# First tile of a fused perceiver kernel: its attention in an order of its own, over two more PSUM banks

**Profiler page.** One profiled execution on the slowest core, in us unless ns is written; L12 is line 12 of the kernel. 1 busy time (PEld: TensorE's weight loads), 2 busy tenths in 40 slices (PEclk: granted clock), 3 DMA queues, 4 the chain that ended last, 5 costly groups with the idle time before them and its releaser, 6 DMA issues.

```text
span 2971.1 us, 60285 instructions
## 1 busy us (share of the span) xinstructions
PE 2851.0 (96%) x23679; PEld 2313.4 (78%) x23723; DVE 1973.6 (66%) x5695; ACT 1818.5 (61%) x4740; POOL 564.6 (19%) x619
## 2 busy tenths in 40 slices
PE   7899999999999999999999999999999999998883
PEld 6778888888888888888888888888888888865462
DVE  3455766776666676767666676667666677667595
ACT  4466666666676666666676666666667666654141
POOL 0011111111011111111111111111111111111274
PEclk9999999999999999999999999999999999999997
DMA  7301211111101111111101111111100111003188
GB/s 252 98 21 67 71 45 44 41 39 36 36 8 40 39 39 38 38 38 38 33 10 33 37 37 37 37 38 38 33 19 23 37 37 37 21 21 104 40 145 231
DMA packets 127963, 154.15 MB, mean 52 GB/s; under 512 B 16041, under 2 KB 117735, under 8 KB 126880
## 3 DMA queue, kind: packets, MB, share of 16 engines
q1 hardware_dynamic: 111168, 133.53, 14.2%
q0 software_dynamic: 15360, 12.57, 2.8%
q10 hardware_dynamic: 1152, 4.19, 0.3%
HBM read 129.31 MB, written 49.91 MB: 60 GB/s over the span
## 4 chain that ended last, share of the span: by engine, by line
PE 89%; DVE 3%; POOL 2%; DMA 2%; issue 2%; ACT 1%; SPq 0%; POOLq 0%; DVEq 0%
PE psS L687 25%; PE psW L687 19%; PE psC L687 12%; PE psB L687 10%; PE psD L687 9%; PE psW L778 5%; PE psD L959 4%; PE psC L839 1%; PE psB L839 1%; PE psB L710 1%; POOL out_x L1372 1%; PE psC L710 1%; DMA out_x<-wv,wq 1%; POOL out_odd L1372 1%; POOL expert_in L1347 1%
## 5 line engine op out<-in xcount | busy, mean ns | idle before, releaser
L687 PE MATMUL psW<-prTA,cx 128*128 128x256 f32 x2048 | 491.5, 383 | 0.7 <-ACT prTA L1080 0.7
L687 PE MATMUL psS<-cxT,qk 128*128 128x256 f32 x2016 | 485.0, 384 | 0.0
L687 PEld LDWEIGHTS psW<-prTA,cx 128*128 128x128 f32 x2048 | 377.4, 190 | 62.8 <-issue 16.6
L687 PEld LDWEIGHTS psS<-cxT,qk 128*128 128x128 f32 x2016 | 364.2, 191 | 45.0 <-issue 0.5
L1458 DVE TENSOR_REDUCE smA<-psS 128x2 f32<-128x512 f32 x252 | 174.3, 692 | 301.8 <-PE psS L687 298.9
L1305 POOL TENSOR_TENSOR stB<-stB,neg_half 128x1 f32<-128x1 f32 x128 | 70.7, 553 | 1594.1 <-DVE stB L1433 1293.8
L1106 ACT ACTIVATE prA<-psS,smA 128x256 f32<-128x256 f32 x504 | 234.3, 470 | 187.9 <-DVE smA L1458 178.4
L1209 ACT ACTIVATE prD<-prD,smD 128x256 f32<-128x256 f32 x504 | 249.6, 498 | 26.2 <-DVE smD L1652 26.2
L1113 ACT ACTIVATE prA<-prA,smA 128x256 f32<-128x256 f32 x512 | 231.0, 502 | 12.2 <-DVE smA L1469 9.3
L1652 DVE CUSTOM_DVE_ANT_0 prD<-psD,mask_add 128x256 f32<-128x256 f32 x504 | 185.2, 419 | 62.3 <-issue 62.3
L1080 ACT ACTIVATE prTA<-psW 128x512 f32<-128x512 f32 x258 | 153.3, 594 | 96.1 <-PE psW L778 88.3
(11 more groups left out here) (328 smaller groups left out, 6056.8 us busy)
## 6 DMA issues: line engine op xcount, KB each, us to landing
cx<-in_ctx SPq DMA_DIRECT2D x32, 512.0 KB
cxT<-in_ctxT SPq DMA_DIRECT2D x64, 256.0 KB
cxD<-in_ctx SPq DMA_DIRECT2D x32, 512.0 KB, 4.1
cxTD<-in_ctxT SPq DMA_DIRECT2D x64, 256.0 KB, 4.7
expert_in<-in_c_empty_rows SPq DMA_DIRECT2D x32, 289.0 KB, 8.5
mask<-in_mask SPq DMA_DIRECT2D x64, 128.0 KB, 2.7
wq<-expert_in SPq DMA_DIRECT2D x17, 289.0 KB, 3.2
out_odd<-in_c_zero_rows SPq DMA_DIRECT2D x17, 256.0 KB
```

Source lines behind the costliest of these rows:

```text
L687: return pe.matmul(out, lhsT, rhs, start=first, stop=last, **kw)
```

**Starting point.**

| | us |
|---|---|
| median of the runs | 2968.77 |
| the profiled execution: own time / span | 2973.2 / 2971.1 |
| PE busy, share of the span | 2851.0, 96% |
| 64 small products, start and length | 1.48, 5.99 |
| first `a_xt` starts (the chain: wkT landed) | 10.13 |
| first tile: scores of unit 0 start | 22.40 |
| first tile: transposes of unit 0 start | 31.29 |
| first tile: scores of units 4, 5, 6, 7 start | 44.73, 50.68, 55.54, 60.40 |
| first tile: `a_v.0`, `a_z.7`, `a_v.1`, `a_y` start | 69.44, 71.39, 74.07, 76.02 |
| second tile: `a_xt` starts | 80.35 |
| issue to landing of the last raw weight (prTC, issued at 9.43) | 10.4 |

**Computes.**

```python
x = x + _L0_xattn_ref(_layernorm(x, axis=-1), ctx_1024, Wq, Wk, Wv, Wo)   # x: (64, 64, 256), ctx: (64, 256, 256)
...
q = (x @ Wq).reshape(B, N, 16, 64)
k = (context @ Wk).reshape(B, M, 16, 64)
v = (context @ Wv).reshape(B, M, 16, 64)
attn = softmax(einsum('bihd,bjhd->bhij', q, k) * 64 ** -0.5)
out = einsum('bhij,bjhd->bihd', attn, v).reshape(B, N, 1024) @ Wo
...
def weight_quant(w):                       # two 256 x 1024 weights of the feed-forward layer
    scale = 1.0 / jnp.clip(jnp.mean(jnp.abs(w)), EPS_Q, None)
    return jnp.clip(jnp.round(w * scale), -1, 1) / scale
```

**Change tried.** The first tile gets lists of its own, which run before the loop; the loop leaves its stages out. In the lists a unit's transposes stand between the mixed context of two units before and the next scores. For this tile the mixed context goes to the two banks of psC in turn; transposes wait for the copy of the last transposes instead of the copy of the mixed context. VectorE does one of the four weight sums after each of units 0 to 3 instead of two after units 0 and 1, and quantises after `a_n` instead of after `a_s`. The weight means move from unit 3 to unit 4. The small products at the start are 88 instead of 64, and 24 more stand before the transposes of unit 0.

```diff
+TENSOR_OPENING = listed("""
+    0:a_xt 0:a_q 0:a_qp.0.0 0:a_qp.1.0 0:a_qp.0.1 0:a_qp.1.1 0:a_s.0 0:a_s.1 0:a_tr.0 0:a_s.2 0:a_z.0 0:a_tr.1
+    0:a_s.3 0:a_z.1 0:a_tr.2 0:a_s.4 0:a_z.2 0:a_tr.3 0:a_s.5 0:a_z.3 0:a_tr.4 0:a_s.6 0:a_z.4 0:a_tr.5 0:a_s.7
+    0:a_z.5 0:a_tr.6 0:a_v.0 0:a_tr.7 0:a_z.6 0:a_z.7 0:a_v.1 0:a_y
+""")
+
+SCALAR_OPENING = listed("""
+    0:a_xt 0:a_q 0:a_qp.0.0 0:a_qp.1.0 0:a_qp.0.1 0:a_qp.1.1 0:a_s.0 0:a_n.0 0:a_s.1 0:a_tr.0 0:a_n.1 0:a_s.2
+    0:a_tr.1 0:a_n.2 0:a_z.0 0:a_s.3 0:a_tr.2 0:a_n.3 0:a_z.1 0:a_s.4 0:a_tr.3 0:a_n.4 0:a_z.2 0:a_s.5 0:a_tr.4
+    0:a_n.5 0:a_z.3 0:a_s.6 0:a_tr.5 0:a_n.6 0:a_z.4 0:a_s.7 0:a_tr.6 0:a_n.7 0:a_z.5 0:a_tr.7 0:a_z.6 0:a_v.0
+    0:a_z.7 0:a_v.1
+""")
+
+VECTOR_OPENING = listed("""
+    0:a_ln 0:a_nx 0:a_q 0:a_qp.0.0 0:a_qp.1.0 0:a_qp.0.1 0:a_qp.1.1 0:a_s.0 0:a_n.0 0:a_s.1 0:a_n.1 0:a_s.2
+    0:a_n.2 0:a_s.3 0:a_n.3 0:a_s.4 0:a_n.4 0:a_s.5 0:a_n.5 0:a_s.6 0:a_n.6 0:a_s.7 0:a_n.7
+""")
...
+        def mixed_bank(t, u):
+            return psC[:, u % 2, :] if t.c == 0 else psW[:]
...
-                    if tile.exists and tile.c < TILES:
+                    if tile.exists and tile.c < TILES and (tile.c or (0, name, args) not in opening):
                         stages[name](tile, *args)
...
+            for _, name, args in opening:
+                stages[name](Tile(0), *args)
...
-            for _ in range(64):
+            for _ in range(88):
                 mm(psB[:, 0, 0:P], onesb[:], onesb[:], True, True)
...
-                if t.c == 0 and u == 3:
+                if t.c == 0 and u == 4:
                     weight_means()
 
             def a_tr(t, u):
+                if t.c == 0 and u == 0:
+                    for _ in range(24):
+                        mm(psD[:, 1, 0:P], onesb[:], onesb[:], True, True)
                 pe.wait_ge(probs.sem, probs.at(t, u))
                 if u == 0:
                     pe.wait_ge(mapped_odd.sem, mapped_odd.at(t, 2))
-                if u:
+                elif t.c == 0:
+                    pe.wait_ge(probsT.sem, probsT.at(t, u - 1))
+                else:
                     pe.wait_ge(mixed.sem, mixed.at(t, u - 1))
...
             def a_z(t, u):
                 pe.wait_ge(probsT.sem, probsT.at(t, u))
+                if t.c == 0 and u == 0:
+                    pe.wait_ge(mapped_even.sem, mapped_even.at(t, 3))
+                    pe.wait_ge(mapped_odd.sem, mapped_odd.at(t, 3))
+                if t.c == 0 and u >= 2:
+                    pe.wait_ge(mixed.sem, mixed.at(t, u - 2))
...
-                        ins = mm(psW[:, c * 2 * P:(c + 1) * 2 * P], cx[...], prTA[:, u % 2, kc, :], kc == 0, kc == KC - 1)
+                        ins = mm(mixed_bank(t, u)[:, c * 2 * P:(c + 1) * 2 * P], cx[...], prTA[:, u % 2, kc, :], kc == 0, kc == KC - 1)
...
-            def sum_weights(half):
+            def sum_weights(n):
+                half, k = n // 2, n % 2
                 dve.wait_ge(s_raw, 16 * len(raw_loads))
-                for k, w in enumerate((up_raw, down_raw)):
-                    dve.tensor_reduce(wsum[:, half, k:k + 1], w[half], AX.X, ALU.add,
-                                      apply_absolute_value=True).then_inc(s_setup_dve, 1)
+                dve.tensor_reduce(wsum[:, half, k:k + 1], (up_raw, down_raw)[k][half], AX.X, ALU.add,
+                                  apply_absolute_value=True).then_inc(s_setup_dve, 1)
...
             def a_s(t, u):
-                if t.c == 0 and u < 2:
+                if t.c == 0 and u < 4:
                     sum_weights(u)
-                if t.c == 0 and u == 3:
+                if t.c == 0 and u == 4:
                     weight_scales()
-                if t.c == 0 and u >= 4:
-                    quantise_weights(u - 4)
 
             def a_n(t, u):
                 dve.wait_ge(exp_done.sem, exp_done.at(t, u))
                 dve.reciprocal(smA[:, u % 2, 2, :], smA[:, u % 2, 1, :]).then_inc(inv_sum.sem, 1)
+                if t.c == 0 and u >= 4:
+                    quantise_weights(u - 4)
```

More of the change, by code:

```diff
@@ L549, in added, with run @@
             return 16 * KC * (E // ADDERS + 1 if e.c == E - 1 else e.c // ADDERS + 1)
-        def run(eng, order, finish, stages, extra=None, late=None):
+        def run(eng, opening, order, finish, stages, extra=None, late=None):
             def body(t):
@@ L656, in traffic @@
                         sp.dma_start(out_odd[bass.ts(n, CAP), :], a["c_zero_rows"]).then_inc(s_tables, 16)
-            run(sp, [], [], {}, traffic)
+            run(sp, [], [], [], {}, traffic)
             for p in range(2):
@@ L784, in a_z @@
                 pe.wait_ge(probsT.sem, probsT.at(t, u))
+                if t.c == 0 and u == 0:
[3 more added lines that the diff above has]
+                    pe.wait_ge(mixed.sem, mixed.at(t, u - 2))
                 for c in range(DC):
                     for kc in range(KC):
-                        ins = mm(psW[:, c * 2 * P:(c + 1) * 2 * P], cx[:, t.par, b * KC + kc, c * P:(c + 1) * P],
+                        ins = mm(mixed_bank(t, u)[:, c * 2 * P:(c + 1) * 2 * P], cx[:, t.par, b * KC + kc, c * P:(c + 1) * P],
                                  prTA[:, u % 2, kc, :], kc == 0, kc == KC - 1)
@@ L1045, in warm @@
                     mm(bank, identb[:], up_w[:, 0, 0:512], True, True)
-            run(pe, TENSOR_ORDER, TENSOR_FINISH, {k: v for k, v in locals().items() if k in STAGE_NAMES}, late=late)
+            run(pe, TENSOR_OPENING, TENSOR_ORDER, TENSOR_FINISH, {k: v for k, v in locals().items() if k in STAGE_NAMES}, late=late)
             def expert_turn(e):
@@ L1125, in a_z @@
                 copy(qk[:, :, b, 4 * quarter:4 * quarter + 4, :],
-                     psW[:].rearrange("p (c h s) -> p c h s", c=DC, h=4)).then_inc(mixed.sem, 1)
+                     mixed_bank(t, u).rearrange("p (c h s) -> p c h s", c=DC, h=4)).then_inc(mixed.sem, 1)
             def a_v(t, half):
@@ L1254, in m_gu @@
                 act.activation(gl[:, 0, :], psC[:, 1, 0:E], ACT.Exp, scale=-1.0).then_inc(route.sem, 1)
-            run(act, SCALAR_ORDER, SCALAR_FINISH, {k: v for k, v in locals().items() if k in STAGE_NAMES}, late=late)
+            run(act, SCALAR_OPENING, SCALAR_ORDER, SCALAR_FINISH, {k: v for k, v in locals().items() if k in STAGE_NAMES}, late=late)
             def expert_turn(e):
@@ L1350, in m_put @@
                     ).then_inc(scattered[t.par], 16)
-            run(pool, GPSIMD_ORDER, GPSIMD_FINISH, {k: v for k, v in locals().items() if k in STAGE_NAMES})
+            run(pool, [], GPSIMD_ORDER, GPSIMD_FINISH, {k: v for k, v in locals().items() if k in STAGE_NAMES})
             for p in range(2):
@@ L1786, in m_put @@
                 dve.tensor_tensor(put[:, p, :], rt[:, 7, :], rt[:, 3, :], ALU.add).then_inc(route.sem, 1)
-            run(dve, VECTOR_ORDER, VECTOR_FINISH, {k: v for k, v in locals().items() if k in STAGE_NAMES}, late=late)
+            run(dve, VECTOR_OPENING, VECTOR_ORDER, VECTOR_FINISH, {k: v for k, v in locals().items() if k in STAGE_NAMES}, late=late)
             def expert_weights(e):
```

**Forecast.** One tile's serial chain bounds the start: from 19.5 us, 33.8 (units) + 2.25 + 0.5 + 4.0 + 3.7 + 0.8 + 1.25 puts the second tile near 66 us, 14.3 less; forecast 2954.5 us, range 2950 to 2960.

**Outcome.** New time over old: 0.995, so faster.

The changed kernel takes 2955.74 us, median of five runs (2950.19 to 2957.55), against 2968.77 us before (2968.63 to 2973.06 over five runs of that kernel). The ratio is 0.995, with a 95% interval of 0.9939 to 0.9961: between 11.6 and 18.1 us less. The profiled execution took 2950.19 us, with a span of 2948.4.

A forecast was written before the change was run, and what follows sets the result against it.

The forecast's parts named there:

- The q projection runs at full clock: Start of first tile: with 88 small products TensorE works until 9.7 us, so the projection takes 2.8 us instead of 6.3.
- Unit 0 gains 2.9 us: First tile: reciprocal behind one weight sum; 24 products, 2.25 us, bound transposes at 6.0 us after scores, not 8.9.
- The products also bridge the idle time: Unit 0: the 24 products fill TensorE's idle time before the second half-clock stretch, where scores and mixed context lost 2.4 us.
- A unit costs 4.25 us: First tile, TensorE: scores 1.9, mixed context 1.9, transposes 0.45 with two banks; 6 to 7 us gained in units 2 to 7.
- nearly a tie: First tile's units: VectorE with quantisation about 4.4 us against TensorE's 4.25; ScalarE some 3.2.
- hide the addition: End of first tile: late products, 1.25 us, cover the addition of 0.43 us before the second tile.
- The gain at the second tile carries to the end: After the second tile's first transpose TensorE is busy almost throughout, so the first tile's gain, 14.3 us, should carry through.
- the clock's gain: Start of first tile: q projection at full clock, so unit 0's scores start near 19.5 us instead of 22.4.
- the eight units: First tile: TensorE work of 33.8 us for the units, at 4.25 us each, counted forward from 19.5 us.

**Why the prediction was right, and where its terms were not.**

The forecast was 2954.5 us, within 2950 to 2960; measured were 2955.74. It said that the first tile is a serial chain, that a gain there carries to the end, and that the second tile would start near 66 us instead of 80.35, 14.3 us less. It started at 63.98, 16.4 us less.

**The main cause is the removed wait for ScalarE's copy of the mixed context: with two more banks a unit's transposes no longer wait for it.** With the mixed context put back into the shared bank, and the two lists adjusted as this needs, the second tile started 8.5 us later, of 16.4 us gained, and the ratio to the kernel before rose from 0.995 to 0.9971. The other 7.9 us remained with one bank. Of them 0.9 lie ahead of unit 0's scores, 3.9 between these scores and unit 0's transposes, where weight sums stand no longer ahead of the reciprocal, and 3.0 behind, where a half-clock stretch of before, some 2.8 us, did not come. With the new lists and banks alone, and weight sums and products as before, the second tile started 15.3 us earlier, but 2.8 of these lie ahead of unit 0's scores, mostly a q projection that met full clock, on which lists and banks do not act; the kernel took 2957.93 us against 2971.4 for the kernel before on the same chip. With the other half alone (split sums, quantisation after the reciprocal, more products) the ratio to the kernel before was 1.0 (0.9991 to 1.001). The Trainium skill says in "PSUM — Partial Sum Buffer", in its summary of rules, that what is read out of PSUM while matmuls run should be in another bank than they write. No run here reads a bank during such a write; the runs show what the waiting costs, and here transposes and mixed context fill the shared bank whole, so the wait guards the data as well. With one bank TensorE waited 6.0 us in seven waits for that copy, and with three banks not once from unit 2's scores to unit 7's.

Point by point:

- *The q projection runs at full clock because 88 products keep TensorE at work until 9.7 us: 2.8 us.* This step failed. The products ended at 7.84 us, since 88 took 6.36 us where 64 had taken 5.99: the fast rate began earlier, and the added ones ran at it. The trace counts 22 products from 4.48 to 5.48 us, against 12 in the kernel before; the granted clock reads 1.00 in both, so that the clock rose there is inferred from the counts. The length of one product, 5.99/64, was a mean over both clocks and could not be multiplied. TensorE idled 2.27 us all the same, and the projection took 5.46 us, a gain of 0.8. Behind 88 products it took 5.5 us in each of three kernels; behind 64 it took 6.3 before the change, and in two kernels with the same program up to there 3.85 us, at full clock, and 6.27, mostly at half. The Trainium skill gives in "TensorE: Matmul & The Clock Gate", section "What you observe", about 107 ns a product for the slow and 56 for the fast part of a row of 64 such products; the trace agrees, with a mean of 94 ns over the 64 and 56 ns (1.34/24) for the 24 that run at full clock.
- *Unit 0 gains 2.9 us, its transposes starting 6.0 us after its scores, bound by 24 products of 2.25 us.* That the reciprocal no longer waits for two pairs of sums was right; that the products set the start was not. They took 1.34 us, and the transposes started 4.97 us after the scores, a gain of 3.9; without the 24 products the distance was the same 4.97 us, with VectorE's sum and reciprocal and ScalarE's step in the chain. Of the gain some 2.9 us come from VectorE's list, which has unit 0's reciprocal ahead of unit 1's maximum (6.0 us with the pairs of sums kept), and 1.0 from splitting the sums.
- *The products also bridge the idle time before the second half-clock stretch, where 2.4 us were lost.* The stretch went away, but not through them: without them unit 2's scores ran at full clock as well (1.73 us), after 1.25 us of idle time. With the pairs of sums and no added products TensorE waited 2.32 us, and they ran at half (3.30 us).
- *A unit costs 4.25 us, which gives 6 to 7 us in units 2 to 7.* It costs 3.90. The step had added two busy times of 1.89 us; in the rows such groups overlap, and the next one starts 1.73 us after the one before. From unit 2's scores to `a_y` the stretch got 11.2 us shorter. Of these, some 2.4 are the half clock of before and 1.1 the late products, which now stand behind `a_y`; some 7.8 us are left for the units, more than the 6 to 7 forecast.
- *VectorE with quantisation needs about 4.4 us, nearly a tie.* It did not bind: the sums and the quantisation stand in no step of the chain.
- *The late products (six that prepare constants of a later layer) hide the addition.* They do, from 62.89 us, with the addition at 63.09. Their place turned out to matter for another reason. With the sums and products changed in the old lists, TensorE came to them 6.6 us sooner, waited 2.55 us for the constants to land at 42.9 us, and ran the late products at a lower clock (2.50 us instead of 1.25): with the weight means, which had moved there (0.4 us), 4.6 of the 6.6 us were given back.
- *The gain at the second tile carries to the end.* It does, in that nothing of it is seen to be lost behind that start. From there to the end of the span it took 2890.8 us before and 2884.4 after, 2890.8 with lists and banks alone, 2885.5 with the other half alone, 2890.3 without the added products, 2891.2 with one bank. These are two groups, and both contain kernels with the new lists and with the old. The median gain of 13.0 us against 16.4 in the trace is within this scatter; the interval of the ratio, 11.6 to 18.1 us, holds both.

Errors of some 2.0 us one way (the clock's gain overstated) and of 2.8 and 0.9 us the other (the eight units and the 24 products taken too long) cancel in part. That the median lies 1.2 us from the forecast is luck as well: the gain in the trace was 16.4 us, not 14.3, and the five runs spread over 7.4 us.

**What to carry to other kernels.**

A first pass through a software pipeline has no other work to hide its waits: give it an order and buffers of its own, even where in the loop one bank is enough. When a stage's gain is worked out, count the distance between starts, not the sum of busy times, and look where in the order the work stands that waits for a load: what arrives earlier may meet it. An idle time that several causes fill at once (here the reciprocal's place, the sums, the products) is gained only once.

**What the runs showed that was not expected.**

The same stretch of program met different clocks in different kernels: the q projection behind 64 products and 2.8 to 2.9 us of idle time took 3.85 us in one profile and 6.27 in another. Short half-clock stretches also appear or not in the last tiles, where TensorE is busy for some 80 to 90% of the time; two of the six profiles have one some 20 us behind the second tile's start as well. The changed kernel's profile, busy time by stretch:

```profile
2640.00:2700.00 60.00, 48.88 (x431) 33.20 (x434) 44.97 (x139) 28.60 (x75) 13.89 (x16) 0.97 0.22 72
...
2760.00:2820.00 60.00, 50.73 (x247) 33.25 (x248) 41.22 (x97) 17.04 (x39) 27.19 (x20) 1.00 0.46 88
```

and the one with lists and banks alone:

```profile
2640.00:2700.00 60.00, 48.20 (x399) 31.98 (x401) 44.59 (x134) 28.52 (x73) 14.70 (x17) 0.93 0.16 52
...
2760.00:2820.00 60.00, 52.52 (x259) 33.66 (x262) 35.11 (x88) 13.69 (x33) 21.26 (x16) 0.94 0.34 69
```

The granted clock is 0.93 and 0.94 in the second and 0.97 and 1.00 in the first, and the second needs 6.4 us longer from the second tile to the end. The two profiles with a mean clock of 0.991 or more and a single such stretch there took 2884.4 and 2885.5 us for this part, the four with several took 2890.3 to 2891.2. Cut into stretches of 3 us from the second tile's start to the end, those with a granted clock under 0.95 lack 20.7 and 20.8 us of full clock in the two and 27.4 to 28.7 in the four, 6.6 to 8.0 more, where the four took 4.8 to 6.8 us longer. Single runs show two groups as well: with the split sums and products alone eight took 2969.1 to 2972.6 us at a mean clock of 0.989 to 0.991, and two took 2965.1 and 2965.7 at 0.992 and 0.991; the five runs of the changed kernel, from 2950.19 us at 0.992 to 2957.55 at 0.989, do not part so clearly. That the clock is the whole of these 6 us is argued from the profiles; no experiment tested it.
